# A decoder layer's setup: projections laid out by DMA, maxima in pairs of banks, and a new order of all queues

## The edit

The diff touches only the setup. The tiles of x and of the block layout are zeroed by VectorE instead of GpSimd, and the projections go from DRAM straight into the block layout by four DMAs, so that GpSimd's copies and the tile between fall away. The two halves of x are loaded by two queues, and the order of the other loads is new. TensorE begins with `keep_warm(8)` instead of `keep_warm(14)`; each unit is two products of the identity with itself. The maxima of sequence 0 are computed in 10 pairs, two banks reduced by one instruction, and one single. Semaphores that two loads shared are split. The lists FILLS, PE_SETUP, ACT_SETUP, DVE_SETUP and POOL_SETUP, and the calls that follow them, have another order; the calls are shown here in part.

```diff
+CHUNK_PAIRS = len(MAXES) // 2
...
-        proj_sb = sb("proj_sb", [128, G, DK])
...
-        mx = [ps(f"mx{i}", [128, 512]) for i in range(2)]
+        mx_pair = ps("mx", [128, 2, 512])
+        mx = [mx_pair[:, i, :] for i in range(2)]
...
+        bank_pairs = [sc[0], sc[1], acc, mx_pair]
...
         def _(sp):
-            after(sp, "pool", "x_zero")
-            for par in range(2):
-                sp.dma_start(x_sb[SLOT * par:SLOT * par + S, :, :],
-                             x.rearrange("(j p) i d -> p i j d", p=2)[par]).then_inc(x_landed, 16)
+            by_pairs = x.rearrange("(j p) i d -> p i j d", p=2)
+            after(sp, "dve", "x_zero")
+            sp.dma_start(x_sb[0:S, :, :], by_pairs[0]).then_inc(x_landed, 16)
+            sp.dma_start(w_self[:, 1, :], sWk).then_inc(wkq_landed, 16)
             sp.dma_start(w_self[:, 2, :], sWv).then_inc(wvo_landed, 16)
             sp.dma_start(w_self[:, 3, :], sWo).then_inc(wvo_landed, 16)
-            sp.dma_start(wv_nat[:], xWv).then_inc(xvo_landed, 16)
-            sp.dma_start(wo_nat[:], xWo.rearrange("(n p) d -> p n d", p=128)).then_inc(xvo_landed, 16)
+            sp.dma_start(wv_nat[:], xWv).then_inc(xv_landed, 16)
+            sp.dma_start(wo_nat[:], xWo.rearrange("(n p) d -> p n d", p=128)).then_inc(xo_landed, 16)
+            sp.dma_start(ctx_nat[:, 0], ctx_in[0].rearrange("(p t) c -> p t c", t=KT)).then_inc(ctx_landed[0], 16)
             for dst, bias in ((sbo_sb, sbo), (xbo_sb, xbo)):
                 sp.dma_start(dst[:], bias.rearrange("(a d) -> a d", a=1).broadcast_to([128, D])).then_inc(bias_landed, 16)
-            for b in range(2):
-                sp.dma_start(ctx_nat[:, b], ctx_in[b].rearrange("(p t) c -> p t c", t=KT)).then_inc(ctx_landed[b], 16)
+            sp.dma_start(ctx_nat[:, 1], ctx_in[1].rearrange("(p t) c -> p t c", t=KT)).then_inc(ctx_landed[1], 16)
...
             def prepare():
-                done("pool", pool.memset(x_sb[:], 0.0), "x_zero")
...
-                done("pool", pool.memset(proj_wide[:], 0.0), "wide_zero")
...
-            def widen_features():
-                pool.wait_ge(proj_landed, 16)
-                for hl in range(HG):
-                    rows = slice(M * hl, M * hl + M)
-                    after(pool, "pool", ("wide", hl - 1) if hl else "minus_half")
-                    for g in range(G):
-                        last = pool.tensor_copy(proj_wide[rows, g, HG * g + hl, :], proj_sb[rows, g, :])
-                    done("pool", last, ("wide", hl))
...
         def _(act):
-            act.dma_start(w_self[:, 1, :], sWk).then_inc(wkq_landed, 16)
+            after(act, "dve", "x_zero")
+            act.dma_start(x_sb[SLOT:SLOT + S, :, :],
+                          x.rearrange("(j p) i d -> p i j d", p=2)[1]).then_inc(x_landed, 16)
             act.dma_start(w_self[:, 0, :], sWq).then_inc(wkq_landed, 16)
-            act.dma_start(proj_sb[:], proj.rearrange("(g h) m d -> (h m) g d", g=G)).then_inc(proj_landed, 16)
-            act.dma_start(wq_nat[:], xWq).then_inc(xqk_landed, 16)
-            act.dma_start(wk_nat[:], xWk).then_inc(xqk_landed, 16)
+            after(act, "dve", "wide_zero")
+            for hl in range(HG):
+                act.dma_start(proj_wide[M * hl:M * hl + M].rearrange("p g h d -> p (g h) d")[:, hl::H + HG, :],
+                              proj.rearrange("(g l) m d -> l m g d", g=G)[hl]).then_inc(proj_landed, 16)
+            act.dma_start(wk_nat[:], xWk).then_inc(xk_landed, 16)
+            act.dma_start(wq_nat[:], xWq).then_inc(xq_landed, 16)
...
+            exp_features(0, 0)
+            exp_features(1, 0)
             context_rows_hi(0, 0, 1)
-            weight_copy("v", 1)
-            exp_features(0, 0)
             vo_copy(0, 0)
-            exp_features(1, 0)
             vo_copy(0, 1)
...
+            done("dve", dve.memset(x_sb[:], 0.0), "x_zero")
+            done("dve", dve.memset(proj_wide[:], 0.0), "wide_zero")
...
             def first_chunk_max(n):
-                j, c = MAXES[n]
                 after(dve, "pe", ("max", n))
-                done("dve", dve.tensor_reduce(max_part[:, j, c:c + 1], bank(("max", n))[:, 0:KC], AX.X, ALU.max), ("max", n))
+                part = max_part[:].rearrange("p j c -> p (j c)")[:, 2 * n:min(2 * n + 2, len(MAXES))]
+                src = bank_pairs[BANK_OF[("max", n)] // 2][:, :, 0:KC] if n < CHUNK_PAIRS else bank(("max", n))[:, 0:KC]
+                done("dve", dve.tensor_reduce(part, src, AX.X, ALU.max), ("max", n))
...
             def turn_x():
-                after(pe, "pool", "ident")
-                keep_warm(14)
                 pe.wait_ge(x_landed, 32)
...
             def turn_features():
-                after(pe, "pool", ("wide", HG - 1))
+                pe.wait_ge(proj_landed, 16 * HG)
...
             def first_maxima(n):
-                j, c = MAXES[n]
                 pe.wait_ge(qhi_ready, 1)
                 for unit in range(TU):
                     after(pe, "act", ("cthi", unit))
-                dst = fill(("max", n))[:, 0:KC]
-                done("pe", mm(dst, q_hi[0][0:C, 128 * j:128 * j + 128], ct_hi[0][0:C, KC * c:KC * c + KC]), ("max", n))
+                for part in range(2 if n < CHUNK_PAIRS else 1):
+                    j, c = divmod(2 * n + part, 3)
+                    dst = fill(("max_" if part else "max", n))[:, 0:KC]
+                    last = mm(dst, q_hi[0][0:C, 128 * j:128 * j + 128], ct_hi[0][0:C, KC * c:KC * c + KC])
+                done("pe", last, ("max", n))
...
+            after(pe, "pool", "ident")
+            keep_warm(8)
+            self_weights("wT_kq", 0, wkq_landed)
             turn_x()
-            self_weights("wT_kq", 0, wkq_landed)
             turn_features()
+            project_x("qT", 0)
+            self_weights("wT_vo", 2, wvo_landed)
             project_x("kT", 1)
-            self_weights("wT_vo", 2, wvo_landed)
-            project_x("qT", 0)
+            values()
+            weight_transposes("k", 1)
...
+            other_heads(5)
             other_heads(3)
...
             other_heads(7)
-            other_queries(6)
...
             other_queries(1)
...
+            turn_first_maxima()
+            other_heads(0)
             other_heads(1)
-            other_queries(4)
-            first_maxima(20)
-            other_heads(5)
-            other_heads(0)
-            turn_first_maxima()
-            other_heads(4)
```

More of the change, by code:

```diff
@@ new lines, in program @@
+            ("wT_kq", 0, "dve", "wT_kq"), ("xT", 1, "dve", "xT"), ("projT", 2, "act", "projT"),
[4 rows of a table added]
+            (("norm", 0), 5, "act", ("norm", 0)), (("norm", 1), 6, "act", ("norm", 1)),
+            (("wT", ("v", 1)), 7, "act", ("wT", ("v", 1))), (("wT", ("v", 0)), 3, "act", ("wT", ("v", 0))),
+            (("xw", (0, 2)), 5, "dve", ("xw", (0, 2))), (("xw", (1, 2)), 6, "dve", ("xw", (1, 2))),
+            (("wvo", (1, 0)), 7, "act", ("wvo", (1, 0))), (("wvo", (1, 1)), 0, "act", ("wvo", (1, 1))),
@@ new lines, in program @@
+            (("wvo", (0, 0)), 3, "act", ("wvo", (0, 0))), (("wvo", (0, 1)), 1, "act", ("wvo", (0, 1))),
+            (("ctx", 0), 3, "dve", ("ctx", 0)), (("phiqT", 0), 2, "act", ("phiqT", 0)),
+            (("kv", 0), 1, "dve", ("kv", 0)), (("xw", (0, 3)), 4, "dve", ("xw", (0, 3))),
+            (("xw", (1, 3)), 2, "dve", ("xw", (1, 3))), (("num", 0), 5, "dve", ("num", 0)),
+            (("phiqT", 1), 6, "act", ("phiqT", 1)), (("phiqT", 2), 1, "act", ("phiqT", 2)),
+            (("kv", 2), 7, "dve", ("kv", 2)), (("ctx", 1), 6, "dve", ("ctx", 1)),
@@ new lines, in program @@
+            (("kv", 1), 3, "dve", ("kv", 1)), (("ctx", 2), 0, "dve", ("ctx", 2)),
+            (("phiqT", 3), 1, "act", ("phiqT", 3)), (("num", 2), 2, "dve", ("num", 2)),
+            (("num", 1), 4, "dve", ("num", 1)), (("ffnT", 0), 7, "act", ("ffnT", 0)),
+            (("mergedT", 0), 3, "act", ("mergedT", 0)), (("kv", 3), 5, "dve", ("kv", 3)),
+            (("self", 0), 1, "dve", ("x1", 0)), (("mergedT", 2), 3, "act", ("mergedT", 2)),
+            (("ffnT", 1), 6, "act", ("ffnT", 1)), (("num", 3), 7, "dve", ("num", 3)),
@@ new lines, in program @@
+            (("self", 2), 2, "dve", ("x1", 2)), (("mergedT", 1), 5, "act", ("mergedT", 1)),
+            (("ffnT", 2), 3, "act", ("ffnT", 2)), (("ctx", 3), 6, "dve", ("ctx", 3)),
+            (("x1T", 0), 4, "act", ("x1T", 0)), (("self", 1), 1, "dve", ("x1", 1)),
+            (("mergedT", 3), 5, "act", ("mergedT", 3)), (("qp", 0), 7, "act", ("qp", 0)),
[5 rows of a table added]
+            (("qr", 2), 1, "act", ("qr", 2)), (("max", 0), 4, "dve", ("max", 0)),
+            (("max_", 0), 5, "dve", ("max", 0)), (("max", 1), 6, "dve", ("max", 1)),
@@ new lines, in program @@
+            (("max_", 1), 7, "dve", ("max", 1)), (("qr", 4), 0, "act", ("qr", 4)),
+            (("max", 2), 2, "dve", ("max", 2)), (("max_", 2), 3, "dve", ("max", 2)),
+            (("max", 3), 4, "dve", ("max", 3)), (("max_", 3), 5, "dve", ("max", 3)),
```

(270 more changed lines are left out.)

159 lines of the change are left out of this document (26 added, 133 removed), and 39 rows, old and new, of tables (ACT_SETUP, FILLS, PE_SETUP).

## The computation

```python
def favorplus_features(x, proj, eps=1e-6):
    xw = einsum('bhtd,hmd->bhtm', x, proj)
    xw = xw - max(xw, axis=-1, keepdims=True)
    return exp(xw) * exp(-0.5 * sum(x * x, axis=-1, keepdims=True)) + eps

# self-attention
phiQ, phiK = favorplus_features(Q / sqrt(dk), proj), favorplus_features(K / sqrt(dk), proj)
KV = einsum('bhtm,bhtd->bhmd', phiK, V)
out_heads = einsum('bhtm,bhmd->bhtd', phiQ, KV) / (einsum('bhtm,bhm->bht', phiQ, sum(phiK, axis=2)) + EPS)
x = layernorm(x + merge(out_heads) @ Wo.T + bo)
# cross-attention
attn = softmax(einsum('bhid,bhjd->bhij', x @ Wq, context @ Wk) * SCALE)
x = layernorm(x + merge(attn @ (context @ Wv)) @ Wo + bo)
# feed-forward
x = layernorm(x + (silu(x @ wg.T) * (x @ wu.T)) @ wd.T)
```

## The kernel as it stood

| what | value |
| --- | --- |
| median of 3 runs | 382.64 us (382.54 to 383.35) |
| the profiled execution's own time | 382.97 us |
| its span in the trace | 381.2 us |
| TensorE matmul busy | 366.4 us, 96% of the span |
| VectorE busy | 274.0 us, 72% |
| ScalarE busy | 226.3 us, 59% |
| GpSimd busy | 107.9 us, 28% |
| TensorE's share of the chain that ended last | 85% |
| DMA's share of that chain | 4% |

### Profiler output for the unedited kernel

How to read it: one execution, slowest core, us unless ns; L and a number is a source line. 1 busy time by engine, 2 the same in 40 slices (tenths; PEclk the granted TensorE clock), 3 DMA queues, 4 the chain that set the end, 5 groups by cost and what they waited for, 6 DMA issues and landing times.

```text
span 381.2 us, 6652 instructions
## 1 busy us (share of the span) xinstructions
PE 366.4 (96%) x2069; PEld 303.7 (80%) x2069; DVE 274.0 (72%) x443; ACT 226.3 (59%) x324; POOL 107.9 (28%) x165
## 2 busy tenths in 40 slices
PE   7889998999999999999999999999999999999994
PEld 6669745788887888888878888888888888888883
DVE  1468784997699679687897697768986896644422
ACT  1386557665865676356765864466667763576710
POOL 7485502030306121404160306013523060003000
PEclk9999999999999999999999999999999999999999
DMA  7710001000011002000020011000200000001000
GB/s 189 195 61 3 3 0 55 7 0 2 1 42 57 3 0 69 31 2 0 5 92 0 0 40 58 0 0 0 97 0 0 10 27 0 0 11 46 0 2 7
DMA packets 8470, 10.63 MB, mean 28 GB/s; under 512 B 2820, under 2 KB 6460, under 8 KB 8452
## 3 DMA queue, kind: packets, MB, share of 16 engines
q1 hardware_dynamic: 7310, 9.30, 8.0%
q10 hardware_dynamic: 1142, 1.09, 1.1%
HBM read 10.08 MB, written 0.25 MB: 27 GB/s over the span
## 4 chain that ended last, share of the span: by engine, by line
PE 85%; issue 5%; DMA 4%; DVE 2%; ACT 1%; SPq 1%; POOL 0%; DVEq 0%; POOLq 0%
PE sc L1232 34%; PE acc L1232 32%; PE mx L1232 16%; DMA ctx_nat<-in_ctx_dram 3%; PE mx L1317 2%; DVE max_part L1000 1%; SPq L426 1%; DMA q_hi<-max_row 1%; ACT p_full L769 0%; DVE p_lo L1017 0%; PE sc L1465 0%; ACT cn_hi L728 0%; ACT ct_hi L721 0%; PE sc L1542 0%; ACT p_hi L774 0%
## 5 line engine op out<-in xcount | busy, mean ns | idle before, releaser
L769 ACT ACTIVATE p_full<-sc 125x896 f32<-125x896 f32 x95 | 87.4, 920 | 104.7 <-PE sc L1232 104.5
L1017 DVE TENSOR_TENSOR p_lo<-p_full,p_hi 125x896 fp32r<-125x896 f32 x95 | 109.8, 1156 | 18.8 <-ACT p_hi L774 17.6
L1000 DVE TENSOR_REDUCE max_part<-mx 128x1 f32<-128x500 f32 x147 | 96.0, 672 | 17.2 <-PE mx L1232 15.5
L774 ACT ACTIVATE p_hi<-sc 125x896 fp32r<-125x896 f32 x95 | 86.7, 912 | 0.0
L1232 PE MATMUL acc<-p_hi,cn_hi 125*97 125x448 f32 x192 | 72.6, 378 | 0.0
L1232 PE MATMUL sc<-q_hi,ct_hi 97*125 97x448 f32 x192 | 72.2, 376 | 0.2 <-DMA q_hi<-max_row 0.2
L1232 PE MATMUL sc<-q_hi,ct_lo 96*125 96x448 f32 x192 | 70.7, 368 | 0.0
L1232 PE MATMUL sc<-q_lo,ct_hi 96*125 96x448 f32 x192 | 70.2, 365 | 0.0
L1232 PE MATMUL acc<-p_lo,cn_hi 125*97 125x448 f32 x192 | 70.1, 365 | 0.0
L1232 PE MATMUL acc<-p_hi,cn_lo 125*97 125x448 f32 x192 | 70.1, 365 | 0.0
L1232 PE MATMUL mx<-ct_hi,q_hi 96*128 96x500 f32 x154 | 61.7, 401 | 2.6 <-DVE max_part L1000 2.0
(11 more groups left out here) (235 smaller groups left out, 383.4 us busy)
## 6 DMA issues: line engine op xcount, KB each, us to landing
ctx_nat<-in_ctx_dram SPq DMA_DIRECT2D x8, 562.5 KB
rsum_all<-rsum_dram SPq DMA_DIRECT2D x7, 336.0 KB, 2.9
wq_nat<-in_L_xattn_Wq_dram ACTq DMA_DIRECT2D x1, 512.0 KB, 5.8
wo_nat<-in_L_xattn_Wo_dram SPq DMA_DIRECT2D x1, 512.0 KB, 9.7
wk_nat<-in_L_xattn_Wk_dram ACTq DMA_DIRECT2D x1, 384.0 KB, 7.3
wv_nat<-in_L_xattn_Wv_dram SPq DMA_DIRECT2D x1, 384.0 KB, 8.7
x_sb<-in_x_dram SPq DMA_DIRECT2D x2, 112.0 KB
ffn_int<-in_L_ffn_w_gate_dram SPq DMA_DIRECT2D x1, 192.0 KB, 7.1
```

The lines of the kernel that those rows point to most:

```text
L769: act.activation(p_full[t % 2][:].rearrange("k (s q) -> k s q", s=2), sc[t % 2][0:KP, :, 0:QH], ACT.Exp)
L774: act.activation(p_hi[t % 3][:].rearrange("k (s q) -> k s q", s=2), sc[t % 2][0:KP, :, 0:QH], ACT.Exp).then_inc(phi_ready, 1)
L1000: dve.tensor_reduce(max_part[:, j, c:c + 1], mx[at % 2][:, 0:KC], AX.X, ALU.max).then_inc(mx_freed, 1)
L1017: dve.tensor_tensor(p_lo[t % 3][:], p_full[t % 2][:], p_hi[t % 3][:].bitcast(F32), ALU.subtract).then_inc(plo_ready, 1)
```

## Timing with the edit

The kernel now needs 0.55% less time.

| | before | after |
| --- | --- | --- |
| median, timed in turn on the same chip (8 runs each) | 383.05 us (382.54 to 384.30) | 381.27 us (379.59 to 383.62) |
| ratio to before, 95% interval | 1 | 0.9945 (0.9919 to 0.9972) |
| the profiled execution's own time and its span | 382.97, 381.2 us | 383.62, 381.0 us |
| granted clock, mean of the profiled execution | 0.999 | 0.987 |

The change takes away half a per cent, about 2.1 us (0.0055 x 383.05). Some executions fall into a slower state, and the ratios leave them out while the medians keep them: one of twelve with the gap filled (385.21 us) and one of four with the large loads later (383.24 us).

What follows compares the result with a forecast made beforehand. TensorE was taken to bound the kernel once the loop runs, so only the loop's start could move: 3.3 us at the setup's beginning and about 0.8 at its end, sum 4.1 us, hence 378.5 us, between 375.6 and 381.2.

Steps and rivals of the forecast that it cites:

- 3.3 us at the beginning of the setup: Start of the setup: fewer idle products, no GpSimd copies, earlier weights and context together save 3.3 us.
- 0.8 us at its end: Behind the last maximum: four head products instead of two run during the DMA of the maxima row, saving about 0.8 us.
- the projections land near 6.5 us: Setup's beginning: four DMAs, issued one after the other, replace GpSimd's 16 copies (2.42 us); guessed to land near 6.5 us.
- the self-attention weights no longer stood behind larger loads: Setup's beginning: these weights no longer share queues with larger earlier loads, removing 0.62 us of waiting at 10.36 us.
- The first feature maximum near 11 us: Setup: the first feature maximum comes near 11 us instead of 14.73, so the features come forward by 3.7 us.
- the paired maxima: Maxima in the setup: pairing halves VectorE's starts, claimed to be worth little beside a full TensorE.
- where 2 were forecast: Kernel's start: sixteen idle products instead of 28 end near 4.9 us, two earlier.
- The rival: Setup: context lands near 19 us, ScalarE holds exponentials behind it, TensorE stalls some 2 us net: 384.5 us; slower 0.07.

## Review

### Why the prediction was right in direction and wrong in its terms

Forecast were 378.5 us, 4.1 us less, from 3.3 us at the beginning of the setup and 0.8 us at its end. Measured were 381.27 us, about 2.1 us less (ratio 0.9945, 0.9919 to 0.9972). That the direction was right is partly luck: in the profiled execution the beginning lost 0.97 us instead of gaining 3.3, and most of the gain came from a stretch where the prediction saw none.

**The main cause.** In the changed kernel the projections land at 8.9 us, and TensorE, which has turned x by 6.31, stands idle for 2.64 us. They land late because their four small DMAs run while the cross-attention's Wv and Wo, issued on the other queue at 3.35 and 3.82 us, load the same DMA engines: the last one took 4.89 us from issue to landing. With those large loads, and what stands behind them on their queue, held until the projections were there, and nothing else changed, the four took 2.0 to 2.6 us, TensorE did not wait for them, and the kernel took 377.92 us (ratio 0.9830). With two of the four issued on the other queue, ahead of the large loads, it took 377.10 us (0.9823). That is the gain that was forecast, and some more. Both edits also brought forward Wk, which TensorE needs a few products later and which the change issues behind the four, at 4.50 us instead of 2.75: it landed at 8.3 and 7.7 us instead of 13.6 (10.1 in the kernel before). How the gain divides between the projections and Wk was not tried.

**The step that failed: the projections land near 6.5 us.** It was called a guess, and the 3.3 us of the beginning hung on it; the projections landed at 8.9. It took no account of what else would be on its way by then. The prediction noticed that the self-attention weights no longer stood behind larger loads, and did not notice that the last projections had been put among them. In the kernel before, the one projection DMA was issued at 1.71 us; now the last is issued at 4.01, behind half of x and the self-attention's Wq on its own queue and after the cross-attention's Wv and Wo on the other. The Trainium skill says in "DMA: Bandwidth & Descriptors", section "Issuing engines are not separate DMA queues", that DMAs initiated by different engines run on the same 16 DMA engines and interleave. The runs agree: loads on one queue held back DMAs on another (up to 4.89 us to landing with them, 2.6 without).

**The first feature maximum near 11 us.** It came at 15.98 us, later than the 14.73 of before. With the large loads held it came at 11.80, with two of the projection DMAs on the other queue at 12.47. The forecast for the beginning, 3.3 us, was then met: TensorE reached the point from which the same products of maxima and queries remain at 42.69 us before, at 43.66 after, and with two of the DMAs on the other queue at 39.09, which is 3.6 us less than before.

**The end of the setup: a second step that failed.** The prediction held that, with TensorE busy all 10 us between 50 and 60, the setup could gain only at its beginning and behind the last maximum; there it counted 0.8 us for the head products that now run behind the turning of the maxima, and it wrote the paired maxima off beside a full TensorE. From that same point to the first score product it took 19.19 us before (42.69 to 61.88) and 17.25 after (43.66 to 60.91), 1.94 us less. In the profiled execution this alone outweighs the loss at the beginning. TensorE's idle in this stretch hardly changed (1.14 us before, 1.08 after); its busy time fell from 18.05 to 16.17 us, for 75 matmul instructions in either, 69 of them the same products of maxima and queries. So a TensorE that the trace shows as busy was not at its limit. VectorE's stretch of maxima fell from 15.4 us (43.22 to 58.66, 21 reductions of 0.67 us with 2.2 us of idle between them) to 12.0 us (45.56 to 57.58, ten of 1.19 us and one of 0.67, without idle worth naming). Which part of the 1.94 us belongs to the pairs and which to the order was not tried.

**The idle products and the clock.** The products end 1.56 us earlier, where 2 were forecast, and TensorE only reached its wait for the projections sooner; with fourteen again instead of eight the kernel took 382.45 us (0.9956, not to be told from 0.9945). The prediction did not think of the clock. In the profiled run of the changed kernel the granted clock fell to 0.50 behind the idle stretch and once more around 20 us. With the gap filled by 12 more idle products it stayed at 1.00, and the time stayed too: 381.45 us (0.9943). TensorE then waited 1.35 us for Wk instead.

**What did not happen.** The rival, ScalarE holding exponentials behind a late context, did not arise in the changed kernel, where ScalarE reached its first context operation at 20.78 us without a wait. It appears in a small way once the beginning is fast: with two of the projection DMAs on the other queue ScalarE waited 1.03 us for the context, and TensorE 1.6 us for ScalarE's copies behind it.

### What to carry to other kernels

When a load on the critical path is split or moved, look at what is on its way at the same moment on every queue: a DMA of a few kilobytes can land late beside a megabyte of other loads, and holding those back by one wait was worth some 4 us here (ratio 0.9945 to 0.9830). Engine time that is saved ahead of a wait only lengthens the wait, so follow the new order to the next transfer that must have landed before counting the saving. And where two engines hand banks to each other, don't take a TensorE that shows as busy for a limit: look at VectorE's whole stretch and its idle too.

### What was not expected of the hardware

- Low granted clock does not add up to lost time one for one. The kernel with the large loads held until the projections were there ran at 0.62 and 0.53 from 15 to 19 us and reached the first score at 56.21 us; the one with two of the projection DMAs on the other queue, at 1.00 throughout its setup, at 56.33, though its first feature maximum was 0.67 us later. So of a lead of 0.67 us it kept 0.12: about half a microsecond was lost over some four microseconds of low clock.
- The same idle stretch does not always bring the clock down. After 2.64 us of idle it fell to 0.57 and 0.50 (the changed kernel); after 2.57 us it stayed at 1.00 and fell only from 25 us on (fourteen idle products instead of eight). The changed kernel's eight executions had mean clocks of 0.987 to 0.996 and took 379.59 to 383.62 us. The Trainium skill says in "TensorE: Matmul & The Clock Gate", Part 1, section "What you observe", that the moment at which the clock rises under sustained products varies from run to run. The spread of these eight mean clocks goes with that, but no run here shows the moments of more than one execution of a kernel.
- The wait of TensorE for the maxima inside the loop, which no kernel here changes, was 2.0 us in the profile before, 2.9 after, and between 1.5 and 2.7 in the others. Of the 0.97 us by which the loop started earlier in the profiled run of the changed kernel, this alone gave 0.9 back.
